# Moving the tails of both halves of attention into the stage that follows, and writing out loops over batches

## The diff under test

In the first half of attention (batches 0 to 3), the last batch's second half of stack loads (for batch 5), its way to DRAM and back, and GpSimd's sum and copy of `v` are no longer done; the second half of attention begins with them. At the end of the second half the last batch's heads are still stored to DRAM and waited for, but the read-back and the sum are done in the next stage (`norm_and_mix`), which has an `att` buffer of its own. There VectorE's sum of the last batch's experts moves from ahead of the first batch to behind the third, and the wait for `A_log` is taken out of the wait for the weights. Loops over batches (`Fori`, on all engines) are written out as Python loops in sixteen places of five stages; the attention's and `norm_and_mix`'s were written out already. A second range of semaphores is cleared in the second half.

```diff
-            with sp.Fori(1, B // 2 - 1) as i:
+            for i in range(1, B // 2 - 1):
...
                 def batch(b, u):
 
-                    for hf in range(2):
-                        if b + 2 < B:
-                            sp.wait_ge(pv_done, b * UNITS + (hf + 1) * (UNITS // 2))
-                            load_stacks(sp, R, b + 2, u, hf)
-                        if b + 1 < hi or b + 1 < B and hf == 0:
-                            place_max(1 - u, hf, b * 2 + 3 + hf)
-                    reshape_out(b, u, b < 2)
+                    next_stacks(b, u, 0)
+                    if b + 1 < B:
+                        place_max(1 - u, 0, b * 2 + 3)
+                    if b + 1 < hi:
+                        next_stacks(b, u, 1)
+                        place_max(1 - u, 1, b * 2 + 4)
+                        reshape_out(b, u, b < 2)
...
+                else:
+                    next_stacks(lo - 1, (lo - 1) % 2, 1)
+                    reshape_out(lo - 1, (lo - 1) % 2, False)
                 place_max(lo % 2, 1, lo * 2 + 2)
...
+                else:
+                    sp.wait_ge(added, hi - 2)
+                    sp.wait_ge(at_done, hi * 4)
+                    sp.dma_start(R["at_dram"][(hi - 1) % 2].rearrange("(h p c) -> p h c", h=H, p=P),
+                                 at[:, (hi - 1) % 2].rearrange("p h t c -> p h (t c)")).then_inc(at_out, 16)
+                    sp.wait_ge(at_out, hi * 16)
...
+                if not opens:
+                    batch(lo - 1, (lo - 1) % 2)
                 for b in range(lo, hi):
...
-                    batch(b, b % 2)
+                    if b + 1 < hi:
+                        batch(b, b % 2)
...
-                        nc.gpsimd.sem_clear(range(min(R["past"]), max(R["past"]) + 1))
+                        for sems in past:
+                            nc.gpsimd.sem_clear(range(min(sems), max(sems) + 1))
...
# norm_and_mix
+            sp.dma_start(att[:], R["at_dram"][(B - 1) % 2].rearrange("(t p d) -> p t d", t=T, p=P)).then_inc(att_in, 16)
...
+                if b == 1:
+                    pool.wait_ge(att_in, 16)
+                    rows = R["acc"][:, (B - 1) * T:]
+                    nc.gpsimd.tensor_tensor(rows, rows, att[:], ALU.add).then_inc(att_added, 1)
...
-            for b in range(len(GATED), B):
-                add_experts(nc, R, b, steps)
...
                 add_normed(b, b % 2)
+                if b == 2:
+                    dve.wait_ge(att_added, 1)
+                    add_experts(nc, R, B - 1, steps)
```

More of the change, by code:

```diff
@@ L213, in _ @@
             nc.gpsimd.memset(R["ks"][:].bitcast(F32), 0.0).then_inc(stacks_zero, 1)
-            with pool.Fori(0, B // 2) as i:
+            for i in range(0, B // 2):
                 for u in range(2):
@@ L276, in _ @@
             third_part(1, 1)
-            with dve.Fori(2, B // 2) as i:
+            for i in range(2, B // 2):
                 for u in range(2):
@@ L321, in _ @@
                 batch(u, u, 0, True)
-            with act.Fori(1, B // 2 - 1) as i:
+            for i in range(1, B // 2 - 1):
                 for u in range(2):
@@ L354, in _ @@
             batch(1, 1, False)
-            with pe.Fori(1, B // 2) as i:
+            for i in range(1, B // 2):
                 for u in range(2):
@@ L469, in reshape_out, with next_stacks @@
                     sp.dma_start(att[:, u], R["at_dram"][u].rearrange("(t p d) -> p t d", t=T, p=P)).then_inc(at_in, 16)
+                def next_stacks(b, u, hf):
+                    if b + 2 < B:
+                        sp.wait_ge(pv_done, b * UNITS + (hf + 1) * (UNITS // 2))
+                        load_stacks(sp, R, b + 2, u, hf)
                 def batch(b, u):
-                    for hf in range(2):
-                        if b + 2 < B:
-                            sp.wait_ge(pv_done, b * UNITS + (hf + 1) * (UNITS // 2))
-                            load_stacks(sp, R, b + 2, u, hf)
-                        if b + 1 < hi or b + 1 < B and hf == 0:
-                            place_max(1 - u, hf, b * 2 + 3 + hf)
-                    reshape_out(b, u, b < 2)
+                    next_stacks(b, u, 0)
[5 more added lines that the diff above has]
+                        reshape_out(b, u, b < 2)
                 if opens:
@@ L764, in attention @@
         part(0, HALF)
+        known = nc.snapshot_sems()
         between()
+        past = (R["past"], nc.allocated_since(known))
         part(HALF, B)
-        nc.prepend_free_semaphores(R["past"])
+        for sems in past:
+            nc.prepend_free_semaphores(sems)
 def most_tiles(rows, experts):
@@ L880, in _ @@
                 gated.output(pe, 1, 1, True)
-                with pe.Fori(1, B // 2 - 1) as i:
+                for i in range(1, B // 2 - 1):
                     for u in range(2):
@@ L1342, in act @@
             batch(u, u, True)
-        with act.Fori(1, B // 2) as i:
+        for i in range(1, B // 2):
             for u in range(2):
@@ L1408, in norm_and_mix @@
         hT_t = sb("hT_t", [P, 2, TAPS - 1 + L])
+        att = sb("att", [P, T, D])
+        att_in, att_added, states_in = sem("att_in"), sem("att_added"), sem("states_in")
         xn_out, xT_out = [sem(f"xn_out{u}") for u in range(2)], [sem(f"xT_out{u}") for u in range(2)]
@@ L1419, in norm_and_mix @@
         block = own.enter_context(nc.Block())
-        LOADS = 16 * (6 + NC)
+        LOADS = 16 * (5 + NC)
         @block.sync
@@ L1430, in _ @@
             sp.dma_start(nw[:, 1:2], A["norm_b"].unsqueeze(1)).then_inc(w_in, 16)
-            sp.dma_start(R["A_log"][:], A["A_log"].rearrange("(c p) n -> p c n", p=P)).then_inc(w_in, 16)
+            sp.dma_start(att[:], R["at_dram"][(B - 1) % 2].rearrange("(t p d) -> p t d", t=T, p=P)).then_inc(att_in, 16)
+            sp.dma_start(R["A_log"][:], A["A_log"].rearrange("(c p) n -> p c n", p=P)).then_inc(states_in, 16)
             def copy_xn(b, u):
@@ L1443, in _ @@
             load_shared_gated(sp, A, R, R["shared_in"])
+            sp.wait_ge(states_in, 16)
             for u in range(2):
@@ L1456, in inverse_roots @@
                 nc.gpsimd.tensor_tensor(rstd[:, u], spread[:, u], minus_half[:], ALU.pow).then_inc(rstd_done, 1)
-            for i in range(0, B // 2):
-                for u in range(2):
-                    inverse_roots(i * 2 + u, u)
+            for b in range(B):
+                inverse_roots(b, b % 2)
+                if b == 1:
+                    pool.wait_ge(att_in, 16)
+                    rows = R["acc"][:, (B - 1) * T:]
+                    nc.gpsimd.tensor_tensor(rows, rows, att[:], ALU.add).then_inc(att_added, 1)
         @block.vector
@@ L1779, in _ @@
             add_experts(0, 1)
-            with dve.Fori(1, B // 2) as i:
+            for i in range(1, B // 2):
                 for u in range(2):
@@ L1888, in _ @@
             batch(1, 1, False)
-            with pool.Fori(1, B // 2) as i:
+            for i in range(1, B // 2):
                 for u in range(2):
@@ L2137, in _ @@
             batch(1, 1, False)
-            with dve.Fori(1, B // 2 - 1) as i:
+            for i in range(1, B // 2 - 1):
                 for u in range(2):
@@ L2243, in act @@
         batch(2, False)
-        with act.Fori(3, B) as b:
+        for b in range(3, B):
             batch(b, False)
```

## What the kernel has to compute

```python
x = L0_attn_x                                   # (8, 512, 128)
xn = _layernorm(x)
x = x + _L0_attn_ref(xn, ...) + _L0_ffn_ref(xn, ...)   # 16 heads of 8; 15 experts, top 3, and a shared one
xn = _layernorm(x)
x = x + _L1_attn_ref(xn, ...) + _L1_ffn_ref(xn, ...)   # state space scan; 16 experts, top 1, and a shared one

def _L0_attn_ref(x, W_qkv, b_qkv):
    qkv = (x @ W_qkv + b_qkv).reshape(B, D, 3, H, p).transpose(2, 0, 3, 1, 4)
    q, k, v = (qkv[0], qkv[1], qkv[2])
    scores = softmax(einsum('bhip,bhjp->bhij', q, k))
    out = einsum('bhij,bhjp->bhip', scores, v)
    return out.reshape(B, D, N)          # no transpose back: heads are laid out one after another
```

## The kernel as it stood

| what | value |
|---|---|
| time, median of 3 runs (lowest to highest) | 1546.57 us (1544.96 to 1547.42) |
| the profiled execution's own time | 1548.7 us |
| its span | 1547.0 us |
| busy: PE, DVE, ACT, POOL | 1218.3, 1120.3, 908.4, 712.9 us |
| first matmul of the second half of attention | 544.77 us |
| max rows of batch 4, second half: store, then load issued | 553.00, 554.43 us |
| stacks of batch 6, first half, issued (half of batch 4 done) | 571.19 us |
| scan of the last stage, DVE: busy, idle before it | 297.7, 28.4 us |
| granted TensorE clock, mean | 0.928 of full speed |

### Profiler output for the unedited kernel

One profiled execution on the slowest core, in us unless ns is written; L12 is line 12 of the kernel. 1 busy time (PEld: TensorE's weight loads), 2 busy tenths in 40 slices (PEclk: granted clock), 3 DMA queues, 4 the chain that ended last, 5 costly groups with the idle time before them and its releaser, 6 DMA issues. The chain is left out here.

```text
span 1547.0 us, 22131 instructions
## 1 busy us (share of the span) xinstructions
PE 1218.3 (79%) x6564; PEld 657.2 (42%) x6564; DVE 1120.3 (72%) x1812; ACT 908.4 (59%) x1481; POOL 712.9 (46%) x634
## 2 busy tenths in 40 slices
PE   4769868888299978885399759977688887888886
PEld 2435412222099912221154339944344443444443
DVE  7767778888255478885431626568799999999996
ACT  3533147777188867776033213477777777777773
POOL 3221076651000063760110360057789788878884
PEclk9789989999699999999599888989799999999999
DMA  3448012442234422421111513210000000000001
GB/s 117 157 142 264 22 43 88 136 130 68 54 106 131 117 75 60 101 61 19 49 49 50 173 46 88 72 43 28 1 1 1 1 1 1 0 0 0 1 0 55
DMA packets 133761, 98.68 MB, mean 64 GB/s; under 512 B 27503, under 2 KB 119873, under 8 KB 133665
## 3 DMA queue, kind: packets, MB, share of 16 engines
q1 hardware_dynamic: 125473, 80.73, 17.9%
q0 software_dynamic: 8192, 16.79, 3.6%
HBM read 48.76 MB, written 40.24 MB: 58 GB/s over the span
## 5 line engine op out<-in xcount | busy, mean ns | idle before, releaser
L2088 DVE TENSOR_TENSOR_SCAN y_h<-y_p_da,y_dbu 128x512 f32<-128x512 f32 x256 | 297.7, 1208 | 28.4 <-ACT y_p_da L2039 14.4
L677 ACT ACTIVATE pr<-p_r 128x1024 f32<-128x1024 f32 x256 | 259.9, 1023 | 95.9 <-PE p_r L588 92.8
L699 DVE TENSOR_REDUCE nmax_sb<-p_r 128x2 f32<-128x1024 f32 x224 | 263.5, 1219 | 34.9 <-PE p_r L565 32.7
L1953 PE MATMUL y_p_y<-y_hc,ident_sb 128*128 128x512 f32 x512 | 244.9, 601 | 12.1 <-DVE y_yz L2112 11.6
L1883 POOL TENSOR_TENSOR y_dbu<-y_du,y_bs 128x512 f32<-128x512 f32 x192 | 239.4, 1271 | 30.3 <-ACT y_bs L2006 23.2
L2039 ACT ACTIVATE y_p_da<-y_dl,A_neg_sb 128x512 f32<-128x512 f32 x256 | 173.2, 688 | 72.6 <-DVE y_h L2088 69.9
L61 POOL DMA_INDIRECT hold_sb<-a_answers,aslot_sb x96 | 91.0, 948 | 160.2 <-POOLq L1013 131.6
L598 PE MATMUL p_o<-pr,va 128*32 128x512 f32 x1024 | 138.1, 612 | 17.5 <-ACT pr L677 9.0
L1873 POOL TENSOR_TENSOR y_hc<-y_h,y_cs 128x512 f32<-128x512 f32 x96 | 126.7, 1341 | 49.5 <-ACT y_cs L2030 49.5
L1953 PEld LDWEIGHTS y_p_y<-y_hc,ident_sb 128*128 128x128 f32 x512 | 95.1, 193 | 90.6 <-issue 71.0
L565 PE MATMUL p_r<-ks_sb,qs_sb 48*128 48x512 bf16 x448 | 88.7, 392 | 34.2 <-ACT pr L677 26.1
(11 more groups left out here) (288 smaller groups left out, 2275.4 us busy)
## 6 DMA issues: line engine op xcount, KB each, us to landing
a_table<-zeros_sb SPq DMA_DIRECT2D x1, 7168.0 KB, 32.9
axs<-a_table SPq DMA_DIRECT2D x28, 256.0 KB, 2.8
a_answers<-ay SPq DMA_DIRECT2D x28, 256.0 KB, 2.2
hold_sb<-in_L_ffn_gate_up_proj SPq DMA_DIRECT2D x1, 4096.0 KB, 13.7
q_parts<-qk_p SPq DMA_DIRECT2D x8, 384.0 KB, 2.6
k_parts<-qk_p SPq DMA_DIRECT2D x8, 384.0 KB, 3.3
qs_sb<-q_parts SPq DMA_DIRECT2D x32, 96.0 KB
ks_sb<-k_parts SPq DMA_DIRECT2D x32, 96.0 KB
```

Of the source, the lines that this page charges most:

```text
L677: nc.scalar.activation(pr[:, w % 2, 2 * x:2 * x + 2], p_r[:, bank("st", 2 * w + x)], ACT.Exp).then_inc(exp_done, 1)
L699: nc.vector.tensor_reduce(nmax[:, t, h:h + HQ + 1:HQ], p_r[:, bank("max", p)], AX.X, ALU.max, negate=True).then_inc(max_done, 1)
L1953: nc.tensor.matmul(p_y[:, c], R["ident"][:], hc[:, n % 4, c], start=n == 0, stop=n == NS - 1).then_inc(y_sum, 1)
L2088: nc.vector.tensor_tensor_scan(h[:, n % 4, c], p_da[:, c], dbu[:, n % 2, c], 0.0, ALU.mult, ALU.add).then_inc(h_done, 1)
```

## On the chip

The edit saved 2.7% of the run time.

The kernel after takes 1504.08 us (median of 3 runs, 1503.06 to 1505.88) where the kernel before takes 1546.57 us. The ratio is 0.9729, with a 95% interval of 0.9706 to 0.9751, so 42.5 us (1546.57 - 1504.08) or 2.7% less.

The account below looks back on a forecast made before the run. The prediction took two serial tails ending in block boundaries, no compute engine, to bound the kernel where work moves; its terms summed to 22 to 37 us, taken as 31 us off 1546.6, so 1515.5 us, range 1507 to 1527.

Parts of the forecast that it names:

- The first tail: End of attention's first half, ahead of the experts: moving the work gives 15.1 us (gap stays) or about 22.5 us (gap goes).
- The empty 8.17 us: Between GpSimd's last result and the next stage, at both tails: taken to belong to GpSimd as last engine, most of it goes.
- The second tail: End of attention's second half: read-back and sum leave the path, 4.1 us if the gap stays, some 11.5 us if it goes.
- the stage behind: Stage after attention: loses about 0.5 us of waiting for A_log and about 2.3 us that showed of VectorE's expert sums.
- The sum of these: All terms together: 22 us with both gaps kept, 37 us with both gone, likelier the latter in most part, so 31 us.
- both gaps: The 8.17 us between GpSimd's last result and the next stage, at each of attention's two tails.
- The start of the second half: Moved stacks and read-back delay the placing of the max rows by some 12 us; with slack, charged 0 to 3 us.
- The written-out loops: Loops over batches written out: give 0 to 3 us, as VectorE hardly idles in the scan.
- The way to slower: Fetching longer code stalls an engine at written-out passes, six stalls of 8 us, no gap gain: 1573 us; slower given 0.03.

## Looking back

### Why the prediction was wrong in size and right in mechanism

The prediction took 31 us off and a range of 1507 to 1527 us; the kernel took 1504.1 us, 42.5 us less than before. The main cause, as it was forecast, is that the two serial tails of attention no longer stand ahead of the next stages: with the tails moved and the loops kept, the kernel took 1510.5 us where the kernel before took 1548.3 us on the same chip, a ratio of 0.9762, which on 1546.6 us is 36.8 us less (34.0 to 39.4). About 16 us of that were not work of the tails at all. They were 8.17 us at each of the two boundaries in which no engine was busy, and which came from GpSimd leaving the stage last, behind 96 indirect transfers (scatters or gathers, addressed row by row) in each half. The runs that show this were made at the first boundary. At the second no such run was made; there the same 8.17 us stood behind 96 gathers, and they were gone once GpSimd had finished 34 us ahead of the boundary.

- **The first tail, forecast to give 15.1 us if the empty 8.17 us stayed and 22.5 us if they went.** 23.0 us went. From the last heads to the experts' first load it was 23.31 us and is 0.29 us.
- **The empty 8.17 us, put down to GpSimd as the last engine, "most of it" to go.** Right as to the engine, and all of it went, at both places. With VectorE doing the last sum and copy in GpSimd's place, in the kernel before, 0.29 us of the empty time were left; with GpSimd made to wait for the last heads, in the kernel after, 8.42 us came back. What was not seen is what makes it: with 48 of the 96 scatters left out it was 4.50 us, with all left out 0.49 us, and in a stage without indirect transfers a late GpSimd cost 0.49 us.
- **The second tail, forecast to give 4.1 to 11.5 us, and 2.8 us more in the stage behind.** 11.9 and 2.7 us by the traces. Both were sized well once the empty time is taken as gone.
- **The sum of these, "22 us with both gaps kept, 37 us with both gone; likelier the latter in most part, so 31 us".** This is the first step that failed, by size: the rows gave two bounds, one of them right (37 against a measured 36.8 us), and the prediction settled between them. In this change GpSimd either leaves last or it doesn't, so the whole stretch stays or the whole stretch goes, and a middle value was the one outcome that the theory didn't allow. Its own argument spoke for the upper bound: the 8.17 us were equal at both boundaries, and absent at the one where GpSimd had nothing to finish. (There it had issued no indirect transfers either, so that place couldn't tell which of the two makes the stretch.)
- **The start of the second half, where the moved work was forecast to cost 0 to 3 us.** From its first matmul to its last heads the second half took 187.1 us, and had taken 186.2 us, so 0.9 us were lost. The placing of the max rows was put off by 5.6 us, not by the 12 us that were forecast, and the middle of the first batch, which needs them, came no later than before.
- **The written-out loops, forecast to give 0 to 3 us.** This is the second step that failed, by size: with the loops alone written out the kernel took 1543.0 us where the kernel before took 1548.2 us on the same chip, a ratio of 0.9967, which on 1546.6 us is 5.1 us less (3.7 to 6.7). The prediction argued from VectorE's idle time in the scan alone, and left the loops of the other stages out. In which stages the 5.1 us lie can't be read from single traces: the last heads of the first half came 2.7 us earlier in the kernel after, 0.8 us earlier with the loops alone written out, and 1.8 us earlier with the tails alone moved, where no loop had changed; so only the timed runs size this term. With it at 5.1 and the tails at 36.8 us the sum is 41.9 us, and 42.5 us were measured. Both sizes were needed: with 37 us for the tails but at most 3 us for the loops the time would have been forecast at 1506.6 us or more, still 2.5 us too long.
- **The way to slower**, six stalls of 8 us for code fetched at the written-out passes, didn't come about: no stage with written-out loops is longer in the kernel after than in the one before, and no run shows such a stall.

One gain of the profiled execution can't be put down to the moved tails or the written-out loops. The second layer's routing was 2.7 us shorter in the kernel after than before (70.4 against 73.1 us), but 73.0 us long with the loops alone written out and 73.3 us with the tails alone moved. What parts them is TensorE's granted clock. Here is the same stretch of that stage, 4 to 8 us after its start, in the kernel after and in the same kernel with one wait of GpSimd added in attention (window, us; busy us of PE, PEld, DVE, ACT and POOL; granted clock, DMA share, GB/s):

```profile
817.00:821.00 4.00, 4.00 (x10) 1.55 (x9) 3.79 (x7) 1.02 (x1) 0.00 (x0) 1.00 1.00 379
826.50:830.50 4.00, 4.00 (x6) 1.63 (x5) 3.19 (x5) 1.02 (x1) 0.00 (x0) 0.50 1.00 385
```

TensorE was busy throughout in both, at 2.4 GHz in the first (10 matmuls) and at 1.2 GHz in the second (6 matmuls), and VectorE then waited 2.3 us more for its products. In the last 12 us of the stage ahead TensorE had been busy for 10.80 us in the first and 10.77 us in the second, at the full clock in both. Over the whole stage the clock was 0.87 in the four executions in which it took 70.2 to 70.4 us (the kernel after among them) and 0.81 or 0.82 in the six in which it took 72.9 to 73.4 us, and kernels with the whole change in them stand in both groups. Why one build meets the lower clock there and another doesn't stays open, and so does why the scan stage took 451.0 us in the kernel after and 448.3 us with that one wait added in attention, at the same clock of 0.95.

### What to carry to other kernels

Look at each stage boundary for the stretch in which no engine is busy, and see which engine left last: if it is GpSimd, and it issued indirect transfers in that stage, let it leave early, and give the last sum or copy to another engine or to the next stage; here that stretch was worth more than the sum and the copy themselves (8.17 against 1.9 us). Where an empty stretch hangs on a yes-or-no question (does this engine still leave last?), forecast one or the other with its chance, not the middle. A tail that only prepares the next part (buffers, a read-back, a sum that is needed later) can be moved behind the boundary at hardly any cost, if there it runs beside work that doesn't need it: 12 loads, a store, a read-back, a sum and a copy cost 0.9 us in the new place.

### What the runs showed of the hardware

- A stage in which GpSimd had issued indirect transfers could not end until some time after GpSimd had reached its end: 0.49 us and about 0.083 us per transfer (0.49 us for none, 4.50 us for 48, 8.42 us for 96 scatters). The same was seen with 96 gathers, at the end of attention's second half in the kernel before (8.17 us), and ahead of the scan with 32 gathers in the stage, the last of them issued only 11 us before GpSimd's end (2.95 us, where the line gives 3.1 us). In attention the transfers themselves had landed long before: the last scatter was issued at 353.7 us, and GpSimd's last copy ended at 413.65 us. The empty time is no operation that the profile shows, and in neither of the two empty stretches of 8.17 us did the trace of before have a DMA packet, of instructions or of data.
- In the kernel after GpSimd has nothing to do in the last 27 us of the first half (the idle time in front of the small clearing, where that was added), and the boundary takes 0.29 us. That the same time passes there too, where nobody waits for it, is inferred from this and not seen.
- What this time is spent on no run here shows. The Trainium skill (DMA: Bandwidth & Descriptors, section SWDGE vs HWDGE vs iDMA) says that the descriptors of transfers issued from GpSimd are computed in software by its own cores and written to rings. Whether the time per transfer at a stage's end has to do with that was not tried.
- TensorE's granted clock differed between builds in a stage that the edits don't touch. With 4.00 us busy in 4.00 us it was at 1.00 (2.4 GHz) in one and at 0.50 (1.2 GHz) in the other, and the stage took 70.4 and 73.4 us.
